# Lower halves of the SiLU-up products shared between Pool and DVE, with stripe maxima and scales spread over later tiles

**Profiler page.** One profiled execution on the slowest core, in us unless ns is written; L12 is line 12 of the kernel. 1 busy time (PEld: TensorE's weight loads), 2 busy tenths in 40 slices (PEclk: granted clock), 3 DMA queues, 4 the chain that ended last, 5 costly groups with the idle time before them and its releaser, 6 DMA issues.

```text
span 905.0 us, 10964 instructions
## 1 busy us (share of the span) xinstructions
PE 862.5 (95%) x3984; PEld 409.3 (45%) x3984; DVE 581.1 (64%) x854; ACT 489.5 (54%) x614; POOL 380.3 (42%) x219
## 2 busy tenths in 40 slices
PE   7999999879999989999999999979899999999996
PEld 4556444334444434444455544424344444444442
DVE  1477968989989978998847767767721411321155
ACT  4778788657886778578624445777620322023110
POOL 0554546656576756485660103757520221022000
PEclk9999999999999999999999999989999999999998
DMA  9950812314132132411500000322110111000111
GB/s 346 416 243 1 318 31 57 69 36 104 43 88 56 64 91 67 114 33 38 129 1 1 1 1 15 65 56 56 33 32 1 24 24 47 0 1 1 47 49 45
DMA packets 83717, 64.29 MB, mean 71 GB/s; under 512 B 75216, under 2 KB 75984, under 8 KB 80848
## 3 DMA queue, kind: packets, MB, share of 16 engines
q1 hardware_dynamic: 83088, 62.56, 23.5%
q10 hardware_dynamic: 576, 1.05, 0.4%
HBM read 41.31 MB, written 4.19 MB: 50 GB/s over the span
## 4 chain that ended last, share of the span: by engine, by line
PE 62%; DVE 17%; issue 5%; ACT 5%; DVEq 5%; POOL 4%; DMA 1%; SPq 1%; ACTq 0%; POOLq 0%
PE bank L1027 13%; PE bank L1020 13%; PE bank L1110 13%; DVE big L1310 6%; PE bank L1084 5%; PE bank L903 5%; DVEq L1311 4%; PE bank L936 3%; DVE sring L1298 3%; PE bank L915 3%; PE bank L978 3%; PE bank L955 3%; POOL attn L568 2%; PE bank L947 1%; ACT x_nat L661 1%
## 5 line engine op out<-in xcount | busy, mean ns | idle before, releaser
L1027 PE MATMUL bank<-x_reg,big 128*128 128x512 f16 x1040 | 248.0, 386 | 13.5 <-ACT sring L723 13.5
L1020 PE MATMUL bank<-x_reg,big 128*128 128x512 f16 x1040 | 242.6, 380 | 9.4 <-DVE sring L1298 9.4
L1027 PEld LDWEIGHTS bank<-x_reg,big 128*128 128x128 fp8e4 (+1 forms) x1040 | 102.2, 99 | 142.3 <-ACT sring L723 19.5
L1298 DVE SCALAR_TENSOR_TENSOR sring<-bank,u_sc,sring 128x512 f32<-128x512 f32 x108 | 80.2, 742 | 133.0 <-PE bank L1027 100.9
L1020 PEld LDWEIGHTS bank<-x_reg,big 128*128 128x128 fp8e4 (+1 forms) x1040 | 101.3, 98 | 136.6 <-DVE sring L1298 11.1
L541 POOL TENSOR_TENSOR attn<-sring,attn 128x512 f16<-128x512 f32 x64 | 114.1, 1783 | 113.0 <-ACT attn L733 109.2
L1084 PE MATMUL bank<-big,attn 128*128 128x512 fp8e4 x512 | 121.0, 379 | 3.5 <-DVE x_reg L1386 3.1
L723 ACT ACTIVATE sring<-bank,g_sc 128x512 f32<-128x512 f32 x108 | 73.1, 677 | 89.5 <-PE bank L1020 89.4
L604 POOL TENSOR_TENSOR attn<-sring,attn 128x512 f16<-128x512 f32 x24 | 34.9, 1453 | 144.6 <-ACT attn L751 144.6
L1310 DVE TENSOR_TENSOR big<-big,attn 128x1408 f32<-128x1408 f32 x42 | 89.3, 2126 | 0.8
L568 POOL TENSOR_SCALAR attn<-big 128x1408 uint8<-128x1408 f32 x36 | 72.8, 2021 | 22.1 <-ACT attn L710 12.5
(11 more groups left out here) (144 smaller groups left out, 1051.9 us busy)
## 6 DMA issues: line engine op xcount, KB each, us to landing
big<-w_in SPq DMA_DIRECT2D x24, 704.0 KB, 4.4
big<-gate_T_in SPq DMA_DIRECT2D x4, 1024.0 KB, 11.9
big<-up_T_in SPq DMA_DIRECT2D x4, 1024.0 KB, 21.6
x_nat<-x_nat_in SPq DMA_DIRECT2D x4, 1024.0 KB, 21.9
big<-down_T_in SPq DMA_DIRECT2D x4, 1024.0 KB, 19.5
x_reg<-x_T_in SPq DMA_DIRECT2D x3, 1024.0 KB, 19.8
out<-x_nat SPq DMA_DIRECT2D x3, 1024.0 KB, 3.9
x_reg<-x_T_in ACTq DMA_DIRECT2D x4, 256.0 KB, 6.0
```

Source lines behind the costliest of these rows:

```text
L1020: m = pe.matmul(gate_ps(n)[:, :], w, x, start=(i == 0), stop=(i == len(ops[0]) - 1))
L1027: m = pe.matmul(up_ps(n)[:, :], w, x, start=(i == 0), stop=(i == len(ops[1]) - 1))
L1298: STT(out=sring[:, n % 2, :], in0=up_ps(n)[:, :], scalar=sc, in1=sring[:, n % 2, :], op0=ALU.mult, op1=ALU.mult).then_inc(f.h, 1)
```

**Starting point.**

- median of 3 runs: 906.46 us (906.15 to 908.25)
- the profiled execution's own time: 906.81 us
- span of its trace: 905.0 us
- PE (TensorE matmul) busy: 862.5 us, 95%
- DVE (VectorE) busy: 581.1 us, 64%
- ACT (ScalarE) busy: 489.5 us, 54%
- POOL (GpSimd) busy: 380.3 us, 42%
- mean granted TensorE clock: 0.99

**Reference program.**

```python
x = L0_attn_x                                    # (4, 512, 512)
x = layernorm(x + attn(x, Wqkv0, bqkv0, Wo0, bo0))
# FFN 0, hidden 2048: w -> sign(w) * (|w| > 0.7 * mean|w|) * scale
x = layernorm(x + bitlinear(silu(bitlinear(x, gate)) * bitlinear(x, up), down))
x = layernorm(x + attn(x, Wqkv1, bqkv1, Wo1, bo1))
# FFN 1, hidden 1376: w -> NF4[searchsorted(bounds, w / absmax)] * absmax
x = layernorm(x + (silu(x @ dq1.T) * (x @ dq2.T)) @ dq3.T)
```

**Patch.**

- The lower half of a SiLU-up product is Pool's in some tiles (first feed-forward: the first 8 of each batch's 16; second: the even ones below 20) and DVE's in the others. For a tile of DVE the product stays in its PSUM bank, where ScalarE reads it for the upper half and DVE for the lower.
- Gate and up products take turns in four PSUM banks. The small sums go to banks of the down product between two batches.
- The residual additions of three batches go from DVE to Pool.
- All eight stripes of maxima have a buffer of their own, and maxima, scales and the second QKV weights' scale come at other tiles; steps of the last three stripes begin one tile earlier.
- The last token tile's down product is made in two halves of 256 columns, and the last layer norm has a shorter root.

```diff
-CUM1 = [NQ * STRIPES0 + min(NQ * STRIPES1, max(0, NQ * STRIPES1 * (n - 3) // 13)) for n in range(N1)]
+CUM1 = [NQ * STRIPES0 + min(NQ * STRIPES1, max(0, NQ * STRIPES1 * (n - 2) // 14)) for n in range(N1)]
...
-ROWS_AT = 14
-MAXROW_AT = (20, 27)
-MAX_AT = {3: 1, 5: 2, 7: 3, 8: 7, 10: 4, 11: 5, 13: 6}
-MAX3_AT = {38: 0, 42: 1, 46: 2, 50: 3}
-AM3_AT = (35, 39, 43, 47)
+ROWS_AT = 8
+LAST_X_AT = 18
+MAX_AT = {3: 1, 5: 2, 7: 3, 13: 4, 19: 5, 22: 6, 25: 7}
+MAX3_AT = {31: 0, 37: 1, 41: 2, 45: 3}
+AM3_AT = (30, 33, 38, 42)
+def lo_on_pool(l, n):
+    return n % NT0 < 8 if l == 0 else n < 20 and n % 2 == 0
+def lo_count(l, n):
+    return sum(lo_on_pool(l, i) == lo_on_pool(l, n) for i in range(n + 1))
...
         def gate_ps(n):
-            return X[(2 * n) % 3]
+            return X[(2 * n) % 4]
         def up_ps(n):
-            return X[(2 * n + 1) % 3]
+            return X[(2 * n + 1) % 4]
+        def last_ps(h):
+            return (Y[TT - 1], gate_ps(N1 - 1))[h][:, 0:256]
...
+        def wait_lo(eng, l, n):
+            eng.wait_ge(ff[l].lo_p if lo_on_pool(l, n) else ff[l].lo_d, lo_count(l, n))
+        def hidden_in(l, n):
+            return sring[:, n % 2, :] if lo_on_pool(l, n) else up_ps(n)[:, :]
...
-            def lo0(n):
-                pool.wait_ge(ff[0].hi, n + 1)
-                pool.tensor_tensor(lring[n % 3], sring[:, n % 2, :], hring[n % 3],
-                                   ALU.subtract).then_inc(ff[0].lo, 1)
...
+            def add_x(b, tiles):
+                if b:
+                    pool.wait_ge(x_lo_st, TT * (X_NUM[b] + 1))
+                else:
+                    pool.wait_ge(at[0].xlo, KT)
+                for t in tiles:
+                    pool.wait_ge(ff[0].y_rd, TT * b + t + 1)
+                    pool.tensor_tensor(x_tile(b, t), x_tile(b, t), xs[b][:, t * H:(t + 1) * H], ALU.add).then_inc(p_add, 1)
...
+                if lo_on_pool(0, n):
+                    lo0(n)
+                if b and j in (2, 3):
+                    add_x(b - 1, (2 * j - 4, 2 * j - 3))
...
+                if lo_on_pool(1, n):
+                    lo1(n)
...
-                wait(act, f.lo, n - 1)
+                if n >= 2 and lo_on_pool(l, n - 2):
+                    wait_lo(act, l, n - 2)
+                else:
+                    wait(act, f.h, n - 1)
                 act.activation(sring[:, n % 2, :], gate_ps(n)[:, :], ACT.Silu, scale=sc).then_inc(f.silu, 1)
...
-                act.activation(hring[n % 3], sring[:, n % 2, :], ACT.Copy).then_inc(f.hi, 1)
+                act.activation(hring[n % 3], hidden_in(0, n), ACT.Copy).then_inc(f.hi, 1)
...
-                if n == 8:
-                    normalize(11, B - 1, range(TT))
+                if LAST_X_AT <= n < LAST_X_AT + TT:
+                    normalize(11, B - 1, (n - LAST_X_AT,))
...
-                elif n == 1:
-                    pe.wait_ge(a.exp, 4 * (B - 1) + 3)
+                if n < 2:
+                    pe.wait_ge(a.exp, 4 * (B - 1) + 2 * n + 1)
                 else:
-                    pe.wait_ge(f.h, n - 1)
+                    pe.wait_ge(f.silu, n - 1)
                 for i, (w, x) in enumerate(ops[0]):
                     m = pe.matmul(gate_ps(n)[:, :], w, x, start=(i == 0), stop=(i == len(ops[0]) - 1))
                 m.then_inc(f.g_mm, 1)
-                if n == 0:
-                    pe.wait_ge(a.exp, 4 * (B - 1) + 2)
+                if n < 2:
+                    pe.wait_ge(a.exp, 4 * (B - 1) + 2 * n + 2)
+                elif lo_on_pool(l, n - 2):
+                    pe.wait_ge(f.h, n - 1)
                 else:
-                    pe.wait_ge(f.silu, n)
+                    wait_lo(pe, l, n - 2)
...
+            def down1_halves():
+                f, b, t = ff[1], B - 1, TT - 1
+                pe.wait_ge(f.y_rd, 4 * (b - 1) + t + 1)
+                pe.wait_ge(f.silu, N1)
+                for h in range(2):
+                    for j in range(NT1):
+                        rows = P if j < NT1 - 1 else LASTROWS
+                        for part, (hp, wp) in enumerate(down1_ops(b, j)):
+                            m = pe.matmul(last_ps(h), hp[0:rows, t * P:(t + 1) * P], wp[0:rows, j, h * 256:h * 256 + 256],
...
-                STT(out=sring[:, n % 2, :], in0=up_ps(n)[:, :], scalar=sc, in1=sring[:, n % 2, :], op0=ALU.mult,
+                STT(out=hidden_in(l, n), in0=up_ps(n)[:, :], scalar=sc, in1=sring[:, n % 2, :], op0=ALU.mult,
                     op1=ALU.mult).then_inc(f.h, 1)
+            def hidden_lo(l, n):
+                f = ff[l]
+                if lo_on_pool(l, n):
+                    return
+                dve.wait_ge(f.hi, n + 1)
+                hi, lo = (hring[n % 3], lring[n % 3]) if l == 0 else hidden1(n // NT1, n % NT1)
+                TTo(lo, up_ps(n)[:, :], hi, ALU.subtract).then_inc(f.lo_d, 1)
...
-                if b >= 1 and j in (2, 3):
-                    add_x(b - 1, (2 * j - 4, 2 * j - 3))
+                steps(steps_at(0, n - 1)[:1])
+                hidden_lo(0, n)
                 lower(0, n - 1)
-                steps(steps_at(0, n - 1))
+                steps(steps_at(0, n - 1)[1:])
                 if b >= 1 and j == 5:
                     wait(dve, ln, 4 * (2 + b))
+                    dve.wait_ge(p_add, TT * b)
...
-                if n == MAXROW_AT[0] + 1:
-                    max_read(0, fac[:, 9:10])
-                if n == 16:
+                if n == 28:
                     w12_scales(1)
-                if n == 24:
+                if n == 9:
                     wqkv1_max()
-                    max_diag(2, fac[:, 4:5])
-                if n == MAXROW_AT[1] + 1:
-                    max_read(1, fac[:, 5:6])
-                if n == 30:
+                if n == NT0 + 4:
                     wqkv1_scale()
-                if n == 33:
+                if n == 29:
...
+            def root(t):
+                var, y, z, _ = (nv[:, 1, k, t:t + 1] for k in range(4))
+                TS(var, mv[:, 1, t, 1:2], EPS, None, ALU.add)
+                dve.drain()
+                TS(y.bitcast(I32), var.bitcast(I32), -0.5, ROOT_BITS, ALU.mult, ALU.add)
+                dve.drain()
+                STT(out=z, in0=y, scalar=var, in1=y, op0=ALU.mult, op1=ALU.mult)
+                dve.drain()
+                STT(out=z, in0=z, scalar=-10.0 / 3.0 * ROOT_0 ** 2, in1=z, op0=ALU.add, op1=ALU.mult)
+                dve.drain()
+                STT(out=y, in0=z, scalar=5.0 * ROOT_0 ** 4, in1=y, op0=ALU.add, op1=ALU.mult)
+                dve.drain()
+                STT(out=z, in0=y, scalar=var, in1=y, op0=ALU.mult, op1=ALU.mult)
+                dve.drain()
+                STT(out=y, in0=z, scalar=-3.0 * ROOT_1 ** 2, in1=y, op0=ALU.add, op1=ALU.mult)
+                dve.drain()
+            def last_apply(t, h):
+                x = x_tile(B - 1, t) if h is None else x_tile(B - 1, t)[:, 256 * h:256 * h + 256]
+                TS(x, x, mv[:, 1, t, 0:1], nv[:, 1, 1, t:t + 1], ALU.subtract, ALU.mult).then_inc(ln_last, 1)
...
-                rsqrt(15, slice(t, t + 1))
-                dve.drain()
-                x = x_tile(B - 1, t)
-                TS(x, x, nv[:, 1, 1, t:t + 1], nv[:, 1, 3, t:t + 1], ALU.mult, ALU.add).then_inc(ln_last, 1)
+                root(t)
+                last_apply(t, None)
+            def last_half(h):
+                dve.wait_ge(ff[1].d_mm, 4 * B + h)
+                y, sc = ytmp[:, 256 * h:256 * h + 256], sc_bc[:, 256 * h:256 * h + 256]
+                TTo(y, last_ps(h), sc, ALU.mult).then_inc(ff[1].y_rd, 1)
+                dve.drain()
+                x = x_tile(B - 1, TT - 1)[:, 256 * h:256 * h + 256]
+                x_rp = x.rearrange("q (p r) -> q r p", r=2)
+                TTo(x_rp, x_rp, y.rearrange("q (r p) -> q r p", r=2), ALU.add)
+                dve.drain()
+                dve.bn_stats(last_stats[:, h, :], x)
...
+            for t in range(TT - 1):
                 finish(B - 1, t)
                 last_layernorm(t)
+            for h in range(2):
+                last_half(h)
+            dve.bn_aggr(mv[:, 1, TT - 1, :], last_stats[:, :, :])
+            dve.drain()
+            root(TT - 1)
+            for h in range(2):
+                last_apply(TT - 1, h)
```

More of the change, by code:

```diff
@@ L1 @@
 from contextlib import ExitStack
+import math
 import numpy as np
@@ L56 @@
 BIG = 2.0 ** 60
+ROOT_1 = 0.5 ** (1.0 / 3.0)
+ROOT_0 = (0.375 * ROOT_1) ** 0.2
+ROOT_BITS = float(0x5F3759DF + round(math.log2(ROOT_0) * 2 ** 23) - 2 ** 31)
 ONE = 8
@@ L155, in build @@
         stats = sb("stats", [P, TT, 6])
+        last_stats = sb("last_stats", [P, 2, 6])
         mv = sb("mv", [P, 2, TT, 2])
@@ L179, in build @@
         td = view(big, 4096, 2048, F8).rearrange("p (k f) -> p k f", k=NT0)
-        amx = [view(big, 6144 + STRIPE * i, STRIPE) for i in range(7)]
+        amx = [view(big, at, STRIPE) for at in (6144, 7552, 11776, 13184, 8960, 10368, 14592, 16000)]
         w12h = view(big, 6144, 5632, F16).rearrange("p (s f) -> p s f", f=P)
@@ L217, in build @@
```

(110 more changed lines are left out.)

15 lines of the change are left out of this document (4 added, 11 removed).

**Outcome.** The kernel now needs 1.1% more time.

The changed kernel takes 917.31 us (median of 4, 916.65 to 917.88) against 906.43 us before: a ratio of 1.0108, 95% interval 1.0095 to 1.0121. It is slower by 1.1%, where 887.5 us had been forecast. The profiled execution took 917.33 us; its span is 915.5 us, against 905.0.

The account below looks back on a forecast made before the run. The prediction set both feed-forwards against TensorE's matmul time, with 16.9 and 19.6 us lost beyond it. It subtracted regained time and a shorter tail: 906.5 - 8 - 9 - 2 = 887.5 us, between 872 and 899.

Parts of the forecast that it names:

- DVE stays nearly full there, so I count only about half of the loss as regained: 8 us.: First feed-forward: of 16.9 us lost beyond TensorE's matmul time, about half, 8 us, was to be regained.
- Moved maxima are work DVE did before.: First feed-forward: maxima at other tiles were taken as no new work for DVE; no time was counted for them.
- An up product no longer waits for the SiLU of the tile before.: TensorE's up products: four banks in place of three were to remove this wait; no separate size given.
- A lower half at about 0.69 us on DVE: Tiles moved to DVE: a lower half costing Pool 1.78 us was to cost DVE about 0.69 us.
- The second feed-forward: Of 19.6 us lost there, about half, 9 us, was to be regained, with less work in Pool's chain.
- The tail: Last product to trace end, 8.1 us: half-width last passes, fewer root steps and a smaller store were to save 2 us.
- The way in which it was to end slower: DVE, awaiting ScalarE's upper halves, falls behind by over 0.4 us in each of 64 tiles: 921 us; chance of slower 0.06.

**Why the prediction was wrong.**

**The main cause.** 887.5 us had been forecast and 917.31 were measured. In the first feed-forward DVE has no room for the lower halves in tiles 8 to 15 and 24 to 31, half of the tiles that were given to it there. With them back on Pool, by one line, the stretch from tile 2's gate product to the second attention fell from 356.0 to 343.3 us and the kernel from 1.0108 of the time before to 0.9980 of it. Keeping them on Pool but leaving in DVE's wait for ScalarE's upper half and the hold on the up bank (the up product two tiles on waits until DVE is done with the bank) gave 346.0 us. So 10.0 of the 12.7 us come only when DVE does the work, and the wait and the hold without the work are worth at most 2.7. Keeping the work on DVE but freeing the bank gave 355.9 us; there the work was 6.1 us dearer, so that the hold costs nothing beside the work isn't shown.

Busy time in groups of eight tiles shows where the room is missing. A group needs TensorE for 8 x 5.18 = 41.4 us. The groups go by the starts of gate products; DVE is up to two tiles behind. Here are tiles 8 to 15, 16 to 23, 24 to 31, 32 to 39 and 40 to 47 of the kernel before, with the lower halves on Pool, and of the changed kernel (length; busy PE, PEld, DVE, ACT, POOL; PEclk):

```profile
138.30:184.50 46.20, 41.95 (x194) 18.55 (x193) 42.06 (x43) 32.60 (x38) 28.53 (x14) 1.00 0.29 61
184.50:229.90 45.40, 41.98 (x195) 18.92 (x195) 41.78 (x47) 32.68 (x37) 28.37 (x15) 1.00 0.32 77
229.90:273.10 43.20, 42.23 (x196) 18.82 (x195) 37.71 (x43) 36.29 (x42) 28.23 (x13) 1.00 0.28 62
273.10:314.90 41.80, 41.55 (x193) 18.65 (x192) 39.78 (x38) 29.07 (x31) 29.46 (x16) 1.00 0.24 62
314.90:361.10 46.20, 43.43 (x193) 19.04 (x192) 38.71 (x40) 35.08 (x41) 26.81 (x15) 0.96 0.30 76
```

```profile
139.00:181.90 42.90, 41.80 (x194) 18.54 (x193) 37.04 (x36) 32.22 (x37) 26.80 (x13) 1.00 0.33 63
181.90:225.60 43.70, 42.18 (x196) 18.85 (x195) 38.11 (x41) 31.66 (x37) 35.78 (x20) 1.00 0.25 62
225.60:272.70 47.10, 42.45 (x193) 18.16 (x192) 41.54 (x52) 35.91 (x40) 25.60 (x13) 1.00 0.31 71
272.70:326.10 53.40, 45.34 (x195) 19.53 (x194) 40.74 (x45) 31.48 (x36) 34.40 (x20) 0.94 0.31 83
326.10:367.60 41.50, 41.50 (x194) 18.80 (x193) 34.77 (x37) 32.22 (x36) 26.18 (x13) 1.00 0.28 66
```

```profile
138.40:188.50 50.10, 44.42 (x194) 19.16 (x193) 44.01 (x48) 34.70 (x41) 15.52 (x7) 0.93 0.27 59
188.50:230.20 41.70, 41.70 (x195) 18.95 (x194) 35.39 (x37) 29.47 (x34) 31.94 (x17) 1.00 0.23 58
230.20:280.40 50.20, 43.81 (x193) 18.85 (x192) 43.27 (x58) 35.91 (x40) 19.95 (x9) 0.97 0.29 67
280.40:333.40 53.00, 45.05 (x195) 19.83 (x194) 41.70 (x47) 30.66 (x35) 29.62 (x17) 0.94 0.31 83
333.40:377.20 43.80, 41.99 (x194) 18.60 (x193) 37.85 (x42) 32.51 (x37) 14.44 (x7) 1.00 0.24 62
```

Lines 1, 3 and 5 of each fence are groups whose lower halves the change gave to DVE. With them on Pool, DVE is busy 37.0 and 41.5 us on lines 1 and 3; with them on DVE 44.0 and 43.3, more than the 41.4 that TensorE needs, and the groups grow from 42.9 and 47.1 to 50.1 and 50.2 us. Where room was left (line 5, DVE busy 34.8 and then 37.9) the group grows by 2.3 us only. In tiles 16 to 23, which stayed with Pool, DVE is busy 35.4 us: there was room on DVE, but in other tiles.

Against the kernel before, the largest growth stands in tiles 32 to 39 (line 4), from 41.8 to 53.0 us, and putting the lower halves back on Pool doesn't mend it: 53.4. With the one-off pieces (maxima, scales and weight halves, which DVE makes once each) near their old places, but lower halves on DVE, this group takes 47.0 us, and tiles 8 to 15 then take 52.9. So the 12.7 us are a net sum: with the lower halves on Pool the groups on lines 1, 2 and 5 are faster than before the change, and the loss in tiles 24 to 39 stays.

**"DVE stays nearly full there, so I count only about half of the loss as regained: 8 us."** This is the step that failed: 17.3 us were lost instead. The budget was taken over the whole feed-forward. By that measure nothing is wrong: DVE is busy 299.8 us of this stretch before and 299.7 after. The 21.4 us of lower halves are balanced by 11.2 us of additions given to Pool and, for the most part of the rest, by shorter dequantization steps (86.9 us before and 76.0 after in their largest group). But tiles run in order and TensorE is never more than two ahead, so what counts is each few tiles.

**"Moved maxima are work DVE did before."** It is the same work, but at other tiles. The second scales, the halves of the second QKV weights and the first w3 maxima stood in tiles 28 to 31, all DVE tiles; putting these and the other maxima near their old places took the ratio from 1.0108 to 1.0050, some 5 us, and the stretch from 356.0 to 352.3 us. The sum had nothing for this. DVE also waited 3.2 us for the transfer of the first w3 maxima. That transfer has to wait for the halves of the second QKV weights, which DVE had made by 283.0 us, but started only at 289.9; what held it up further isn't shown. Moving that piece alone gave 0.0019 of the ratio, which is within the intervals. With lower halves and places both undone the stretch is 341.3 us against 338.7 before: the last 2.6 us no run explains.

**"An up product no longer waits for the SiLU of the tile before."** True: before, it waited 5.2 us for that, and now not at all. But in the tiles of DVE it waits instead for DVE's lower half two tiles back, 20.8 us in all, and the sum had no term for this wait. With lower halves on Pool and places near the old ones, gate and up products wait 1.7 us in place of 9.6, but the down products wait 8.2 us for Pool's lower halves in place of 0.3, and nothing is gained. What the fourth bank is worth alone wasn't run.

**A lower half at about 0.69 us on DVE.** Right: 692 ns, between 691 and 693 in all 66 of the changed kernel's, also in the 13 that ran beside an instruction of Pool. Out of SBUF, in the run that freed the bank, the same subtraction took 691 to 1672 ns. The Trainium skill, page "SBUF — State Buffer", section "SBUF: two separate sides", has it that DVE and GpSimd take turns at a shared port pair, for whole instructions, where a DVE operation has two inputs in SBUF and the GpSimd operation reads SBUF; the trace agrees: with one input in PSUM none was slowed, and with two in SBUF six of the eight that ran beside Pool took 1504 to 1672 ns and all others 691 to 694.

**What was not in the sum: the clock.** TensorE's granted clock stood at 1.2 GHz for 16.9 us of the stretch, in four pieces that came with waits of 4.1, 2.7, 4.4 and 3.5 us, against 3.4 us before. TensorE's busy time in the stretch grew by 5.7 us with it, on top of 11.3 us of longer waits.

**The second feed-forward and the tail.** Both went the way that was forecast. Up to its first down product the second feed-forward lost 19.6 us before and 13.3 after: 6.3 us regained where 9 were counted. TensorE's waits fell there from 13.2 to 8.5 us and its busy time from 129.0 to 127.5 us. Of the first 22 tiles Pool kept 10 lower halves, and DVE was busy 101.2 us of 135.9 in place of 95.9 of 142.2. Which of the changes gave the 6.3 us no run separates: none undid the lower halves or the fourth bank in this part. The tail became 1.0 us shorter where 2 were counted: from the last product to the last normalization it went from 4.9 to 3.9 us (0.8 by passes of 0.42 in place of 0.69, 0.2 by a shorter root), but normalization in two halves takes 0.73 us in place of 0.55, so the smaller store gave nothing more.

**The way in which it was to end slower**, at 921 us, was that DVE, waiting in order for ScalarE's upper half before each lower half, falls behind its steps. The measured 917.3 us lie near, but by luck: this wait and the held bank together are worth 2.7 us without the work, and the work, with the places of the one-off pieces, was the larger part.

What stays open, beside what was said above: how far the lower halves on DVE would pay in tiles where DVE has room, as in 16 to 23 of the changed kernel, where it is busy 35.4 us. The first eight tiles of every batch won't do: in 32 to 39 it is busy 40.7 us with all lower halves on Pool.

**What to carry to other kernels.**

An engine's busy share over a stage says little about whether it can take more work: where buffers let the others run only a few iterations ahead, sum it over a few (here groups of eight showed it), and give new work to the iterations with room. One-off pieces belong into that sum, at the tiles where they stand. When a bank or a buffer is added, look for the next wait on the same chain before counting the old one as gained.

**What was unexpected in the hardware.**

A wait of TensorE cost more than its length. After a wait of 2.7 us that ended at 245.1 us, the granted clock was at 1.2 GHz from 245.6 to 249.0 us, and eight products took 3.21 us in place of 1.89. Within a wait of 4.1 us that ended at 182.6 us, the clock was at 1.2 GHz from 180.7 us on, until 187.4, and eight products took 3.59 us in place of 1.89. A subtraction on DVE with one input in PSUM took 691 to 693 ns, also beside instructions of Pool, and up to 1672 ns with both inputs in SBUF.
